# Splitting 54 instead of 51 of the 64 tiles of a block in an fp32 product on one core

## What was changed

54 tiles of a block are split, in 18 chunks ("runs") of three, and 10 stay plain. Each chunk is now three neighbouring tiles given by a table. Eight chunks instead of seven have one tile of a1 copied by VectorE. In one chunk of a block (number 1, `WHOLE`) GpSimd makes all three tiles of a2 and VectorE none. The order in which TensorE takes the three a1 tiles becomes 2, 1, 0. The number of chunks is now a multiple of two and of three, so the loops run over single blocks instead of pairs. In the first block, chunks from number 12 are split, 44 tiles are plain before them (43 before the change), and the buffer of unsplit n has 27 tiles instead of 31 and other points at which it is reused.

```diff
-PLAIN = (0, 4, 8, 12, 19, 32, 33, 34, 38, 42, 49, 53, 57)
+PLAIN = (0, 4, 11, 18, 28, 35, 39, 43, 47, 57)
+RUNS = ((1, 3), (5, 3), (8, 3), (12, 3), (15, 3), (19, 3), (22, 3), (25, 3), (29, 3), (32, 3), (36, 3), (40, 3), (44, 3), (48, 3), (51, 3), (54, 3), (58, 3), (61, 3))
+PLAIN_AHEAD = (1, 1, 0, 1, 0, 1, 0, 0, 1, 0, 1, 1, 1, 1, 0, 0, 1, 0)
 SPLIT = tuple(k for k in range(64) if k not in PLAIN)
-CHUNKS = len(SPLIT) // WIDE
-PLAIN_AHEAD = (1, 1, 1, 1, 0, 1, 1, 1, 0, 1, 1, 1, 0, 1, 1, 1, 0)
-FIRST = 11
-COPIED = (2, 4, 6, 8, 10, 12, 14)
-EARLY_AT = (0, 6, 12, 19, 27, 0, 7, 13)
-EARLY = 31
-BASE_AT = (11, 13)
+CHUNKS = len(RUNS)
+FIRST = 12
+COPIED = (2, 4, 6, 8, 10, 12, 14, 16)
+WHOLE = (1,)
+EARLY_AT = (0, 6, 13, 20, 0, 6, 12, 20)
+EARLY_FREE = (0, 0, 0, 0, 2, 4, 6, 8)
+EARLY = 27
+BASE_AT = (10, 15)
...
 # GpSimd
-            def trailing_parts(i, odd, c):
-
-                s, n = slot(odd, c), chunk(i, c)
+            def trailing_parts(i, c):
+
+                n, t0, t1 = chunk(i, c), 0 if c in WHOLE else 1, width(c)
...
                 pool.wait_ge(a1_ready, n + 1)
+                if c in WHOLE and c in COPIED:
+                    pool.wait_ge(a1_copied, copies(i, c) + 1)
                 if reused(i, c):
                     pool.wait_ge(a2_used, n - SLOTS + 1)
-                nc.gpsimd.tensor_tensor(a2_sb[:, s, 1:WIDE, :], adj_of(c, 1),
-                                        a1_sb[:, c % PARTS, 1:WIDE, :].bitcast(F32), ALU.subtract).then_inc(a2_pool, 1)
+                nc.gpsimd.tensor_tensor(a2_sb[:, c % SLOTS, t0:t1, :], adj_of(c, t0),
+                                        a1_sb[:, c % PARTS, t0:t1, :].bitcast(F32),
+                                        ALU.subtract).then_inc(a2_pool, 1)
...
 # TensorE
-                for t in (1, 2, 0):
+                for t in reversed(range(width(c))):
                     if t == 0 and c in COPIED:
                         pe.wait_ge(a1_copied, copies(i, c) + 1)
...
 # ScalarE
                 if reused(i, c):
-                    act.wait_ge(a2_dve, n - SLOTS + 1)
-                nc.scalar.activation(lead_of(s), adj_of(c), ACT.Copy, scale=BELOW).then_inc(lead_ready, 1)
+                    if (c - SLOTS) % CHUNKS in WHOLE:
+                        act.wait_ge(d_ready, n - SLOTS + 1)
+                        if (c - SLOTS) % CHUNKS in COPIED:
+                            act.wait_ge(a1_copied, copies(i, c - SLOTS) + 1)
+                    elif c >= SLOTS:
+                        act.wait_ge(a2_dve, halves(i, c - SLOTS) + 1)
+                    else:
+                        act.wait_ge(a2_dve, halves(i - 1, c - SLOTS + CHUNKS) + 1)
+                nc.scalar.activation(lead_of(c), adj_of(c), ACT.Copy, scale=BELOW).then_inc(lead_ready, 1)
...
 # VectorE
-                if reused(i, c):
-                    dve.wait_ge(a2_used, n - SLOTS + 1)
-                nc.vector.tensor_tensor(a2_sb[:, s, 0:1, :], adj_of(c, 0, 1), lead_of(s, 0, 1).bitcast(F32),
-                                        ALU.subtract).then_inc(a2_dve, 1)
+                if c not in WHOLE:
+                    if reused(i, c):
+                        dve.wait_ge(a2_used, n - SLOTS + 1)
+                    nc.vector.tensor_tensor(a2_sb[:, c % SLOTS, 0:1, :], adj_of(c, 0, 1),
+                                            lead_of(c, 0, 1).bitcast(F32), ALU.subtract).then_inc(a2_dve, 1)
...
 # every engine: the loop over blocks
-            with dve.Fori(0, BLOCKS // 2 - 1) as pair:
-                whole_block(pair * 2 + 1, 1)
-                whole_block(pair * 2 + 2, 0)
-            whole_block(BLOCKS - 1, 1)
+            with dve.Fori(1, BLOCKS) as i:
+                for c in range(CHUNKS):
+                    trailing_parts(i, c, add_large if c == 0 else None)
+                    if c == 0:
+                        add_small(i)
```

More of the change, by code:

```diff
@@ L54, in first_tile, with width, split_tile @@
 def first_tile(c):
-    return SPLIT[c * WIDE]
+    return RUNS[c][0]
+def width(c):
+    return RUNS[c][1]
+def split_tile(c):
+    return sum(width(n) for n in range(c))
 def plains_ahead(c):
@@ L64, in last_chunk @@
 def last_chunk(u):
-    return max(min(c for c in range(CHUNKS) if k in SPLIT[c * WIDE:(c + 1) * WIDE] or
+    return max(min(c for c in range(CHUNKS) if first_tile(c) <= k < first_tile(c) + width(c) or
                    k in [PLAIN[p] for n in range(c + 1) for p in plains_ahead(n)])
@@ L80, in gnn_layer, with halves @@
     assert F == P and UNITS * TILES_U == KT == len(PLAIN) + N_SPLIT and BLOCKS * BT == KT and UNITS % RING == 0
-    assert TILES_G == 2 * TILES_U == 2 * BT and BLOCKS % 2 == 0 and N_SPLIT == CHUNKS * WIDE
-    assert all(first_tile(c) + 2 == SPLIT[c * WIDE + 2] for c in range(CHUNKS)) and sum(PLAIN_AHEAD) == len(PLAIN)
-    assert all(first_tile(c) // (RING * TILES_U) == (first_tile(c) + 2) // (RING * TILES_U) for c in range(CHUNKS))
+    assert TILES_G == 2 * TILES_U == 2 * BT and CHUNKS % SLOTS == CHUNKS % PARTS == 0
+    assert SPLIT == tuple(k for c in range(CHUNKS) for k in range(first_tile(c), first_tile(c) + width(c)))
+    assert all(first_tile(c) // (RING * TILES_U) == (first_tile(c) + width(c) - 1) // (RING * TILES_U)
+               for c in range(CHUNKS)) and sum(PLAIN_AHEAD) == len(PLAIN)
     def chunk(i, c):
         return (i - 1) * CHUNKS + (CHUNKS - FIRST + c)
-    def slot(odd, c):
-        return (c + odd + FIRST) % SLOTS
     def reused(i, c, slots=SLOTS):
         return not (isinstance(i, int) and i == 0 and c < FIRST + slots)
[L97 to L101, removed]
+    def halves(i, c):
+        wide, late = CHUNKS - len(WHOLE), sum(n not in WHOLE for n in range(FIRST, CHUNKS))
+        return (i - 1) * wide + (late + sum(n not in WHOLE for n in range(c)))
     def copies(i, c):
-        before = sum(n < c for n in COPIED)
         late = sum(n >= FIRST for n in COPIED)
-        if isinstance(i, int) and i == 0:
-            return before - (len(COPIED) - late)
-        return late + (i - 1) * len(COPIED) + before
+        return (i - 1) * len(COPIED) + (late + sum(n < c for n in COPIED))
     def unit_landed(i, u):
@@ L174, in unsplit_of, with adj_of, lead_of @@
             return early_h[:, EARLY_AT[g]:EARLY_AT[g] + SPLIT_AT[g + 1] - SPLIT_AT[g], :]
-        def adj_of(c, t0=0, t1=WIDE):
+        def adj_of(c, t0=0, t1=None):
             at = first_tile(c) % (RING * TILES_U)
-            return adj_sb[:, at + t0:at + t1, :]
-        def lead_of(s, t0=0, t1=WIDE):
-            return lead[:, s * WIDE + t0:s * WIDE + t1, :]
+            return adj_sb[:, at + t0:at + (width(c) if t1 is None else t1), :]
+        def lead_of(c, t0=0, t1=None):
+            at = c % SLOTS * WIDE
+            return lead[:, at + t0:at + (width(c) if t1 is None else t1), :]
         begin_loaded = sem("begin_loaded")
@@ L305, in trailing_parts @@
                                             ALU.add).then_inc(base_summed, 1)
-            def whole_block(i, odd):
-                for c in range(CHUNKS):
-                    trailing_parts(i, odd, c)
             for g in range(GROUPS):
@@ L314, in _ @@
             for c in range(FIRST, CHUNKS):
-                trailing_parts(0, 0, c)
-            with pool.Fori(0, BLOCKS // 2 - 1) as pair:
-                whole_block(pair * 2 + 1, 1)
-                whole_block(pair * 2 + 2, 0)
-            whole_block(BLOCKS - 1, 1)
+                trailing_parts(0, c)
+            with pool.Fori(1, BLOCKS) as i:
+                for c in range(CHUNKS):
+                    trailing_parts(i, c)
         @block.tensor
@@ L349, in plain_product, with cross_products, leading_products, trailing_products @@
                                  start=(p == 0), stop=False)
-            def cross_products(i, odd, c):
+            def cross_products(i, c):
                 pe.wait_ge(d_ready, chunk(i, c) + 1)
-                for t in range(WIDE):
-                    mm = nc.tensor.matmul(large[:, :], e_sb[:, c * WIDE + t, :], d_sb[:, slot(odd, c), t, :],
-                                          start=False, stop=(c == CHUNKS - 1 and t == WIDE - 1))
+                for t in range(width(c)):
+                    mm = nc.tensor.matmul(large[:, :], e_sb[:, split_tile(c) + t, :], d_sb[:, c % SLOTS, t, :],
+                                          start=False, stop=(c == CHUNKS - 1 and t == width(c) - 1))
                 mm.then_inc(d_used, 1)
-            def leading_products(i, odd, c, first):
+            def leading_products(i, c, first):
                 pe.wait_ge(a1_ready, chunk(i, c) + 1)
-                for t in (1, 2, 0):
+                for t in reversed(range(width(c))):
                     if t == 0 and c in COPIED:
                         pe.wait_ge(a1_copied, copies(i, c) + 1)
-                    mm = nc.tensor.matmul(small[:, :], h1_sb[:, c * WIDE + t, :], a1_sb[:, c % PARTS, t, :],
-                                          start=(first and t == 1), stop=False)
```

(79 more changed lines are left out.)

## The computation

```python
def setup_inputs(seed=0):     # x (8192, 128), adj (8192, 8192), h (8192, 128), all float32
    ...

def _layernorm(x, axis=-1, eps=1e-05):
    m = jnp.mean(x, axis=axis, keepdims=True)
    v = jnp.var(x, axis=axis, keepdims=True)
    return (x - m) / jnp.sqrt(v + eps)

def reference(x, adj, h):
    n = jnp.maximum(_layernorm(x, axis=-1), 0.0)
    return x + 0.9 * (adj @ n) + 0.1 * h
```

## Baseline

| | |
|---|---|
| time, median of 3 runs | 771.53 us |
| profiled execution, its own time | 772.44 us |
| span of the profiled execution | 770.2 us |
| TensorE matmul busy | 763.1 us (99%) |
| VectorE busy | 723.2 us (94%) |
| ScalarE busy | 710.1 us (92%) |
| GpSimd busy | 660.7 us (86%) |
| granted TensorE clock | 1.000 |
| chain that ended last | TensorE 97% of the span |
| DMA, mean over the span | 371 GB/s |

### Profiler output for the unedited kernel

One profiled execution on the slowest core, in us unless ns is written; L12 is line 12 of the kernel. 1 busy time (PEld: TensorE's weight loads), 2 busy tenths in 40 slices (PEclk: granted clock), 3 DMA queues, 4 the chain that ended last, 5 costly groups with the idle time before them and its releaser, 6 DMA issues.

```text
span 770.2 us, 11232 instructions
## 1 busy us (share of the span) xinstructions
PE 763.1 (99%) x2923; PEld 543.1 (71%) x2923; DVE 723.2 (94%) x840; ACT 710.1 (92%) x604; POOL 660.7 (86%) x307
## 2 busy tenths in 40 slices
PE   8999999999999999999999999999999999999998
PEld 5556777777777777777777777777777777777775
DVE  6988999999999999999999899999999999999996
ACT  4899989989899898989989899898999989899894
POOL 0249899998999899898998999899898999999987
PEclk9999999999999999999999999999999999999999
DMA  8999999999999999999999999999999999999990
GB/s 359 418 418 390 349 418 342 404 368 365 398 341 421 368 371 375 365 411 359 388 379 357 409 336 417 367 369 385 357 420 351 388 382 354 411 337 414 371 364 27
DMA packets 45230, 285.40 MB, mean 371 GB/s; under 512 B 5152, under 2 KB 5152, under 8 KB 12448
## 3 DMA queue, kind: packets, MB, share of 16 engines
q1 hardware_dynamic: 45072, 285.23, 95.4%
q10 hardware_dynamic: 144, 0.00, 0.0%
HBM read 281.02 MB, written 4.19 MB: 370 GB/s over the span
## 4 chain that ended last, share of the span: by engine, by line
PE 97%; DMA 1%; issue 1%; POOL 1%; SPq 0%; DVE 0%; DVEq 0%; POOLq 0%
PE large L355 23%; PE small L374 23%; PE small L365 23%; PE large L348 22%; PE large L339 4%; DMA room<-x_t 1%; PE lead L331 1%; POOL a_sb L297 0%; POOL room L304 0%; SPq L230 0%; DVE room L575 0%; POOL room L300 0%; SPq L226 0%; SPq L248 0%; SPq L247 0%
## 5 line engine op out<-in xcount | busy, mean ns | idle before, releaser
L297 POOL TENSOR_TENSOR a_sb<-adj_sb,a_sb 128x1024 fp32r<-128x1024 f32 x261 | 623.7, 2410 | 58.8 <-PE small L374 30.7
L584 DVE SCALAR_TENSOR_TENSOR d_sb<-lead,adj_sb 128x1536 fp32r<-128x1536 f32 x261 | 457.6, 1753 | 21.7 <-PE large L355 21.6
L471 ACT ACTIVATE lead<-adj_sb 128x1536 fp32r<-128x1536 f32 x261 | 375.9, 1440 | 5.2 <-DVE a_sb L594 5.2
L476 ACT ACTIVATE a_sb<-adj_sb 128x1536 fp32r<-128x1536 f32 (+1 forms) x261 | 339.6, 1301 | 30.1 <-PE small L365 28.7
L355 PE MATMUL large<-d_sb,e_sb 128*128 128x512 f32 x783 | 304.6, 497 | 0.0
L355 PEld LDWEIGHTS large<-d_sb,e_sb 128*128 128x128 f32 x783 | 147.2, 188 | 113.2 <-issue 95.7
L374 PE MATMUL small<-a_sb,h_sb 128*128 128x512 f32 x783 | 222.5, 392 | 0.8 <-POOL a_sb L297 0.7
L365 PE MATMUL small<-a_sb,h_sb 128*128 128x512 f32 x783 | 221.8, 392 | 0.0
L348 PE MATMUL large<-adj_sb,plain_h 128*128 128x512 f32 x396 | 201.8, 591 | 0.0
L594 DVE TENSOR_TENSOR a_sb<-adj_sb,lead 128x512 fp32r<-128x512 f32 x261 | 176.9, 678 | 0.0
L374 PEld LDWEIGHTS small<-a_sb,h_sb 128*128 128x128 f32 x783 | 146.6, 188 | 35.5 <-issue 2.3
(11 more groups left out here) (30 smaller groups left out, 100.1 us busy)
## 6 DMA issues: line engine op xcount, KB each, us to landing
adj_sb<-adj_t SPq DMA_DIRECT2D x256, 1024.0 KB, 6.9
room<-x_t SPq DMA_DIRECT2D x18, 256.0 KB, 5.8
room<-h_t SPq DMA_DIRECT2D x16, 256.0 KB, 5.6
out_t<-room SPq DMA_DIRECT2D x16, 256.0 KB, 5.6
room<-x_t SPq DMA_DIRECT2D x7, 512.0 KB, 13.4
touch<-adj_t ACTq DMA_DIRECT2D x1, 2.0 KB, 3.2
```

The costliest lines, as they stand in the source:

```text
L297: nc.gpsimd.tensor_tensor(a2_sb[:, s, 1:WIDE, :], adj_of(c, 1), a1_sb[:, c % PARTS, 1:WIDE, :].bitcast(F32), ALU.subtract).then_inc(a2_poo ...
L471: nc.scalar.activation(lead_of(s), adj_of(c), ACT.Copy, scale=BELOW).then_inc(lead_ready, 1)
L476: nc.scalar.activation(a1_sb[:, c % PARTS, t0:WIDE, :], adj_of(c, t0), ACT.Copy, scale=BELOW).then_inc(a1_ready, 1)
L584: nc.vector.scalar_tensor_tensor(d_sb[:, s, :, :], lead_of(s).bitcast(F32), 1.0 + 1.0 / HALF, adj_of(c), ALU.mult, ALU.subtract).then_inc( ...
```

## A guess before measuring

The prediction took TensorE to bound the kernel at 46.49 us a block; TensorE's -0.66 us would be outweighed by fuller engines waiting at the rings, giving about 46.95 us a block, +7 us in all: 778.5 us, range 770.5 to 788.

## Timing with the edit

Slower: a run takes 2.2% more time than it did.

The changed kernel takes 788.97 us (median of 4 runs, 783.38 to 793.46) against 771.57 us before (median of 4). It is 17.4 us slower. The ratio of the runs is 1.0216, with a 95% interval of 1.0187 to 1.0245; the two medians alone give 1.0226. Its runs also spread over 10 us, where those of the kernel before lay within 1.1 us. The profiled execution took 787.67 us, its span is 785.7 us.

A forecast was written before the change was run, and what follows sets the result against it.

The forecast's parts named there:

- TensorE bounds the kernel before: Whole blocks before the change: 46.49 us each, TensorE busy in all 190 us of the stretch at full granted clock.
- TensorE's work shrinks by 0.66 us a block: TensorE, per block: -2.70 us for three unsplit tiles, +2.04 us for one run, leaving 45.8 us; alone worth 10 us.
- VectorE rises to 46.7, ScalarE to 46.4, GpSimd to 46.1 us of a block: Added work per block: VectorE about +2.3 us, ScalarE +2.35 us, GpSimd +3.6 us at most, using up VectorE's and ScalarE's idle time.
- the way to the other side: VectorE's and ScalarE's start-up after idle vanishes, loads near 46.2 us, no ring loss, 768 us; faster was given 0.10.
- Four nearly equal engines on rings of two and three slots lose 0.45 us a block: TensorE begins waiting for d and a2; a block takes about 46.95 us, +0.45 us, or +7 us in all.
- The head of the kernel keeps its length: Head, before the fifteen later blocks: keeps its work and its length, so no change in time there.

## Looking back

### Why the direction was right and the size and its cause were wrong

The prediction said slower, 778.5 us with a range of 770.5 to 788; the time was 788.97 us. That the direction came out right was luck, as the main cause of the measured slowdown is one that the prediction does not hold: GpSimd waits at chunk 10 of a block for the load of the base tiles, which has not landed, and TensorE waits for the a2 behind it. With this step alone moved to chunk 12 the changed kernel took 767.35 us (772.39 us for the kernel before on the same chip) and the wait was gone; with the step left in place and the loads issued one unit of adj earlier it took 766.0 us (beside 772.01 us). Without the late load the change is a gain of 0.7 to 0.8%, and the late load costs 788.97 - 767.35 = 21.6 us.

- **TensorE bounds the kernel before.** Right: it was busy for all 190.00 us of a stretch of 190, while VectorE and ScalarE were idle for 8 to 10 us of it, and nearly all the idle time before VectorE's d (21.6 of 21.7 us over the kernel) was waiting for TensorE. The Trainium skill, in "Perfetto Trace Analysis", section "Identifying the Most-Contended Engine", calls matmul busy time a poor measure of how close TensorE is to its limit, since its matmuls are pipelined. This case agrees: with the base step at chunk 12, TensorE still showed 189.75 us of 190, although an a1 tile more on ScalarE slowed the kernel by 4.8 us (to 772.17 us), which it could not do if TensorE set the pace alone.
- **TensorE's work shrinks by 0.66 us a block (three unsplit tiles at 0.90 us out, a run at 2.04 us in), worth 10 us.** Not tested: the block fell to 46.26 us on average with the base step at chunk 12, 0.23 us under the 46.49 us of before, and to 46.11 us in thirteen of fifteen blocks with the loads issued earlier. There the other engines held the block, and no run shows what TensorE alone would take.
- **VectorE rises to 46.7, ScalarE to 46.4, GpSimd to 46.1 us of a block.** Direction right, size too high for VectorE and ScalarE. With the loads issued earlier both were busy for all of 190 us in blocks of 46.11 us, so their loads are at most that, not 46.7 and 46.4. A ninth copied tile, which adds 0.6 us to VectorE, made the block 46.70 us, so for VectorE 46.11 us is the load itself. GpSimd came to 188.41 of 190 us, 45.7 us a block, where 46.1 us had been predicted. The 44.4 and 44.1 us of before were busy times with pauses in them. Neighbours overlap by nearly 0.1 us (in the timeline of before, a d of 1.75 us at 339.67 us has its successor at 341.33 us), an instruction after a pause does not, and VectorE had about five pauses a block: by this estimate 0.4 of the 0.6 us vanish when it runs without them; the rest stays open. This is the way to the other side that the prediction named, with 768 us as its time, and the kernel without the late load came out at it.
- **Four nearly equal engines on rings of two and three slots lose 0.45 us a block.** This step failed: such a loss was not there. With the base step at chunk 12 ScalarE was busy in 190.00 and VectorE in 189.92 us of 190, so rings of two and three slots were enough to keep both full. The change there gives 0.23 us a block back where the prediction took 0.45 us away.
- **What was left out.** The diff moved the base step of GpSimd from chunk 11 to chunk 10, and the prediction put that at nothing without a reason. In the trace of the kernel before (timeline; SyncE's issue of the x load, the a2 for which the load must be there, and the first base operation):

```profile
460.12 0.83 SPq L234 DMA_DIRECT2D room<-x_t  x1
...
469.47 2.40 POOL L297 TENSOR_TENSOR a_sb<-adj_sb,a_sb 128x1024 fp32r<-128x1024 f32 x1 [0.20 <-PE small L374]
471.95 0.62 POOL L300 TENSOR_SCALAR room<-room 128x512 f32<-128x512 f32 x1
```

  That is 9.4 us from issue to need, for a load that took 5.8 us to land as a median. With the step alone moved to chunk 10 in that kernel, 6.7 us were left (issue at 413.40 us, GpSimd free at 420.10 us). In the changed kernel the issue of 463.56 us met a need at 469.45 us, 5.9 us later. So one chunk earlier took 2.7 us of the 3.5, and the new split the other 0.8 us.
- **The load also landed later with the new split.** In the kernel before, the x loads of the fifteen blocks landed 4.7 to 6.0 us after their issue. With the new split they took 5.8 to 8.8 us in the slow kernel and 5.9 to 9.3 us with the base step at chunk 12, where nobody waited for them. The rows of before gave 6.7 us against at most 6.0 us: they showed a risk, and not a loss of this size.
- **Neither half is enough by itself.** With the step moved one chunk earlier in the kernel before, 774.15 us against 772.39 us (ratio 1.0023), two of fifteen blocks were hit, by loads that took 8.2 us. With the new split and the step at its old chunk 11, the kernel took 769.03 us (772.01 us for the kernel before on that chip). Together they cost 17.4 us: the need, 5.9 us after the issue, then lies at the short end of the load's landing times, and it was missed in fourteen of fifteen blocks.
- **Why slack did not take it up.** In the kernel before, GpSimd is idle for 4 us of a block, yet a wait of 1.67 us at one chunk made the block 1.5 us longer. TensorE needs that a2 next, and a2 has two slots, so by the code only the lead that GpSimd has at that chunk counts. That is argued and not tested apart.
- **The head of the kernel keeps its length.** Nearly: the first block end came at 66.7 instead of 68.3 us, 1.6 us of gain. With the base step at chunk 12 it came at 66.9 us, so of the 4.9 us by which that span is shorter than the one of before 1.4 us are the head's.

What makes such a load take 8.5 us rather than 5.8 is shown only in part. 256 KB at the 371 GB/s of the page would take 0.7 us, so most of the time is not the load's own transfer; the DMA engines are 97% busy there. In the fifteen blocks behind the head, in all eight kernels, the x load landed 1.9 to 2.5 us after the unit of adj issued ahead of it. What differs is that unit: in the slow kernel's ninth block it landed 8.1 us after its own issue, in the eighth 5.9 us. And it is issued 5.0 us after the unit before it in the kernel before, but 2.9 us after it with the new split (2.0 us with the loads issued one unit earlier), with more units close together ahead of the load. The Trainium skill, in "DMA: Bandwidth & Descriptors", section "Queues, rings and completion order", says that on each DMA engine the descriptors of one issuing queue are consumed in ring order. The landings agree: in the slow kernel's ninth block the unit of adj (1 MB) ahead of the load landed at 470.11 us, the load at 472.07 us and the unit behind it at 474.54 us, all issued by SyncE in this order. (The store and the h load, issued between them, landed at 470.76 and 470.48 us, the later one first.) No run changed the backlog alone, so that the closer issues make the load late is argued, and why the unit ahead of it was later in some blocks than in others stays open.

### What to carry to other kernels

Read a diff for moved waits as well as for moved work: for every load whose consumer moves, take from the trace the time from its issue to its need, and hold it against the spread of its landing times, not their median, with room beyond it. Here the change itself widened the spread: 4.7 to 6.0 us before it, 5.8 to 8.8 us after it. An engine with slack over a block still holds everything up if it waits at a step whose result is needed next. When the work of several engines is balanced anew, measure the gain with such a late transfer taken away before the split itself is blamed.

### What the runs showed of the hardware

- Small loads behind large ones on a busy queue landed late: a 256 KB load of a base tile took 5.8 us to land as a median before the change, 7.0 us after it and 7.4 us with the base step at chunk 12, with the DMA engines 97 to 98% busy at about 380 GB/s. In a bad block it was 8.5 us.
- A late load of this kind also makes a kernel's time unsteady: 783.38 to 793.46 us over four runs, against 767.14 to 767.69 us with the consumer two chunks later.
- ScalarE and VectorE can be kept at 190.00 and 189.92 us busy of 190 with two shared slots between them, with TensorE and GpSimd at 189.75 and 187.94 us beside them (190.00 and 190.00, 189.96 and 188.41 us with the loads issued earlier).
- Busy time counted while an engine has pauses overstates what the work takes without them: VectorE's 44.4 us a block of before plus 2.3 us of new work gave 46.7 us, and it ran in 46.11 us.
